# Mixture attention: rows turned in a step's last slot, a gate chain of fewer operations in the step's first half, the exponential taken of the logits, weights copied by ScalarE

### What does this kernel compute?

```python
def _gating(flat_hs, sim, gates, min_experts):
    logits = _normalize(flat_hs, -1) @ _normalize(sim, 0) - jax.nn.sigmoid(gates)
    gated = jax.nn.relu(logits)
    mask = (gated > 0).astype(gated.dtype)
    inactive = jnp.sum(mask, axis=1) == 0
    _, idx = jax.lax.top_k(logits, min_experts)
    onehot = jnp.sum(jax.nn.one_hot(idx, logits.shape[-1], dtype=gated.dtype), axis=1)
    put = inactive[:, None] & (onehot > 0)
    mask = jnp.where(put, 1.0, mask)
    masked = jnp.where(mask > 0, gated, -jnp.inf)
    return jax.nn.softmax(masked, axis=-1)
...
n1 = _layernorm(x, ln1_w, ln1_b)
rw = _gating(n1.reshape(b * t, c), smha_sim, smha_gates, MIN_ATT).reshape(b, t, -1)
q = jnp.einsum('btc,ech,bte->bth', n1, q_proj, rw)          # 8 experts, 256 -> 128; k and v likewise
...
attn = jnp.einsum('bts,bsh->bth', jax.nn.softmax(scores, axis=-1), v)
attn_out = jnp.einsum('bth,ehc,bte->btc', attn, o_proj, rw)
hs = x + attn_out
```

### What does the change do?

In the gate: the operations that made `gated`, `peak` and `shifted` are gone, two one-column memsets take their places, the exponential is taken of the logits once the second link of the chain is done (`GATE_LOGIT`), and the product behind it first raises the exponential to at least 1. In mixture attention: `turn_n` is called for sequence s+3 in the last slot of a step instead of s+2 in the first, `dot_gate` one slot earlier; VectorE runs `gate_first` and `gate_last` in the first half of its step, ahead of `sum_scale`; `guard`, `squares` and `root` move to the end of a step, one sequence further on; `keep_gate` goes from VectorE to ScalarE; GpSimd adds the first output part ahead of `add_hs`. The diff, with some context left out:

```diff
@@ -798,14 +798,13 @@
 
 
-GATE_BEFORE, GATE_STEPS = 6, 11
+GATE_LOGIT, GATE_BEFORE, GATE_STEPS = 2, 6, 11
 
 
 def gate_tiles(sb, n):
 
-    one = {f: sb(f"gate_{f}", [P, n]) for f in ("square_sum", "squared", "rnorm", "peak", "none", "total")}
-    all_ = {f: sb(f"gate_{f}", [P, n, E]) for f in ("partial", "logit", "gated", "best", "tied", "above", "key", "order",
-                                                    "active", "shifted", "exp")}
+    one = {f: sb(f"gate_{f}", [P, n]) for f in ("square_sum", "squared", "rnorm", "none", "total")}
+    all_ = {f: sb(f"gate_{f}", [P, n, E]) for f in ("partial", "logit", "best", "tied", "above", "key", "order", "active", "exp")}
     return named(n=n, **one, **all_)
 
@@ -847,7 +846,7 @@
         last = stt(T.logit[:, i, :], dots[:, i, 0:E], T.rnorm[:, i:i + 1], T.partial[:, i, :], ALU.mult, ALU.add)
     then(last)
-    ts(T.gated[:], T.logit[:], 0.0, None, ALU.max)
+    dve.memset(S.carrier[:, 1:2], 0.0)
     for i in each:
         last = dve.max(T.best[:, i, :], T.logit[:, i, :])
@@ -855,11 +854,9 @@
         stt(T.tied[:, i, :], T.logit[:, i, :], second, S.rank[:, i, :], ALU.is_ge, ALU.mult)
         ts(T.above[:, i, :], T.logit[:, i, :], second, 2.0 * E, ALU.is_gt, ALU.mult)
-    ts(T.peak[:], T.best[:, :, 0], 0.0, None, ALU.max)
     then(ts(T.none[:], T.best[:, :, 0], 0.0, None, ALU.is_le))
     then(dve.tensor_tensor(T.key[:], T.tied[:], T.above[:], ALU.add))
-    for i in each:
-        ts(T.shifted[:, i, :], T.gated[:, i, :], T.peak[:, i:i + 1], None, ALU.subtract)
+    dve.memset(S.carrier[:, 1:2], 0.0)
     for i in each:
         last = dve.max(T.order[:, i, :], T.key[:, i, :])
@@ -875,7 +872,7 @@
     then(dve.scalar_tensor_tensor(T.active[:], T.logit[:], 0.0, T.active[:], ALU.is_gt, ALU.add))
     dve.wait_ge(exp_done, index + 1)
-    then(dve.tensor_tensor(T.exp[:], T.exp[:], T.active[:], ALU.mult))
+    then(dve.scalar_tensor_tensor(T.exp[:], T.exp[:], 1.0, T.active[:], ALU.max, ALU.mult))
     then(dve.tensor_reduce(T.total[:], T.exp[:], AX.X, ALU.add))
     then(dve.reciprocal(T.total[:], T.total[:]))
@@ -1032,12 +1029,10 @@
 
                 def step(s, b):
-                    first, one, two = is_(s, 0), has(s, 1), has(s, 2)
+                    first, one, two, three = is_(s, 0), has(s, 1), has(s, 2), has(s, 3)
                     for e in range(E):
                         if one:
                             project(s + 1, 1 - b, e ^ 1)
-                        if e == 0 and two:
-                            turn_n(s + 2, b)
                         if e == 1:
                             turn_qk(s, b)
@@ -1050,14 +1045,17 @@
                         if e in (0, 2, 3, 5) and not first:
                             project_out(s - 1, {0: 1, 2: 0, 3: 2, 5: 3}[e])
-                        if e == 2 and two:
+                        if e == 1 and two:
                             dot_gate(s + 2, b)
+                        if e == E - 1 and three:
+                            turn_n(s + 3, 1 - b)
 
                 for s in range(2):
...
                 for e in range(E):
                     project(0, 0, e ^ 1)
+                turn_n(2, 0)
                 parities(pe, NS, step, 4)
                 for n in (1, 0, 2, 3):
@@ -1084,12 +1082,12 @@
                 def round_n(s, b):
                     act.wait_ge(M.tn_ready, s + 1)
-                    wait(act, M.q_odd_made, 4 * (s - 1))
+                    wait(act, M.q_even_made, 4 * (s - 1))
                     act.activation(nT[0][:, b], nT_ps, ACT.Copy).then_inc(M.nhi_ready, 1)
 
                 def gate_exp(s):
-                    act.wait_ge(M.gate_step, GATE_STEPS * s + GATE_BEFORE)
-                    act.activation(T.exp[:], T.shifted[:], ACT.Exp).then_inc(M.gate_exp, 1)
+                    act.wait_ge(M.gate_step, GATE_STEPS * s + GATE_LOGIT)
+                    act.activation(T.exp[:], T.logit[:], ACT.Exp).then_inc(M.gate_exp, 1)
 
                 def weigh_odd(s, b, e):
@@ -1138,29 +1136,35 @@
                                        ).then_inc(M.o_odd_read, 1)
 
+                def keep_gate(s, b):
+                    act.wait_ge(M.gate_ready, s + 1)
+                    wait(act, M.o_even_added, 4 * (s - 1))
+                    act.activation(rw_out[:, b, :], rw[:, b, 0, :], ACT.Copy).then_inc(M.kept, 1)
+
                 def step(s, b):
                     first, one, two, three = is_(s, 0), has(s, 1), has(s, 2), has(s, 3)
+                    if two:
+                        round_n(s + 2, b)
+                    keep_gate(s, b)
                     if three:
                         norm(s + 3, 1 - b)
-                    if two:
-                        squares(s + 2, b)
                     if one:
                         weigh_odd(s + 1, 1 - b, 1)
-                    if two:
-                        round_n(s + 2, b)
                     if not first:
                         weigh_out(s - 1, 1 - b, 1)
...
                     if one:
                         weigh_odd(s + 1, 1 - b, 3)
+                    if two:
+                        gate_exp(s + 2)
                     exps(s)
                     if not first:
                         weigh_out(s - 1, 1 - b, 2)
-                    if two:
-                        gate_exp(s + 2)
                     if one:
                         weigh_odd(s + 1, 1 - b, 5)
                     keep_p(s)
+                    if three:
+                        squares(s + 3, 1 - b)
                     if one:
                         weigh_odd(s + 1, 1 - b, 7)
@@ -1175,6 +1179,7 @@
                 for e in range(1, E, 2):
                     weigh_odd(0, 0, e)
+                squares(2, 0)
                 parities(act, NS, step, 4)
                 weigh_out(NS - 1, 1, 1)
@@ -1197,12 +1202,8 @@
                 def gate_last(s, b):
                     wait(dve, M.odd_read, 4 * (s - 1))
+                    wait(dve, M.kept, s - 1)
                     gate_after(dve, T, rw[:, b], M.gate_exp, M.gate_step, s, M.gate_ready)
-
-                def keep_gate(s, b):
-                    dve.wait_ge(M.gate_ready, s + 1)
-                    wait(dve, M.o_odd_read, 4 * (s - 1))
-                    dve.tensor_copy(rw_out[:, b, :], rw[:, b, 0, :]).then_inc(M.kept, 1)
 
                 def weigh_even(s, b, e):
@@ -1262,30 +1263,29 @@
 
                 def step(s, b):
-                    first, one, two = is_(s, 0), has(s, 1), has(s, 2)
-                    keep_gate(s, b)
+                    first, one, two, three = is_(s, 0), has(s, 1), has(s, 2), has(s, 3)
+                    if two:
+                        rest_n(s + 2, b)
                     if one:
                         weigh_even(s + 1, 1 - b, 0)
                     if two:
-                        rest_n(s + 2, b)
-                        guard(s + 2)
+                        gate_first(s + 2)
+                    row_max(s)
                     if not first:
                         weigh_out(s - 1, 1 - b, 0)
                     if one:
                         weigh_even(s + 1, 1 - b, 2)
-                    row_max(s)
                     if two:
-                        gate_first(s + 2)
+                        gate_last(s + 2, b)
                     sum_scale(s)
                     if one:
...
                     if not first:
                         weigh_out(s - 1, 1 - b, 3)
-                    if two:
-                        gate_last(s + 2, b)
-                    if not first:
                         stats(s - 1, 1 - b)
+                    if three:
+                        guard(s + 3)
                     rest_a(s)
                     if one:
@@ -1297,6 +1297,7 @@
                 for e in range(0, E, 2):
                     weigh_even(0, 0, e)
+                guard(2)
                 parities(dve, NS, step, 4)
                 weigh_out(NS - 1, 1, 0)
@@ -1346,16 +1347,18 @@
                     if three:
                         affine(s + 3, 1 - b)
-                    if two:
-                        root(s + 2)
+                    if not first:
+                        add_out(s - 1, 0)
                     if not (first or is_(s, 1)):
                         add_hs(s - 2, b)
                     if not first:
-                        for n in range(4):
+                        for n in range(1, 4):
                             add_out(s - 1, n)
                     if one:
                         for n in range(3):
                             add_odd(s + 1, 1 - b, n)
+                    if three:
+                        root(s + 3)
 
                 for s in range(2):
@@ -1363,6 +1366,7 @@
                 for n in range(3):
                     add_odd(0, 0, n)
+                root(2)
                 parities(pool, NS, step, 4)
                 add_hs(NS - 2, 0)
@@ -1614,8 +1618,8 @@
 
                 def gate_exp(p):
-                    pool.wait_ge(M.gate_step, GATE_STEPS * p + GATE_BEFORE)
```

(3 more changed lines are left out.)

### What did one profiled run look like?

One profiled execution on the slowest core, in us unless ns is written; L12 is line 12 of the kernel. 1 busy time (PEld: TensorE's weight loads), 2 busy tenths in 40 slices (PEclk: granted clock), 3 DMA queues, 4 the chain that ended last, 5 costly groups with the idle time before them and its releaser, 6 DMA issues. The chain is left out here.

```text
span 3323.6 us, 86059 instructions
## 1 busy us (share of the span) xinstructions
PE 3024.0 (91%) x26992; PEld 2619.5 (79%) x26992; DVE 2447.1 (74%) x6657; ACT 1841.4 (55%) x6739; POOL 1492.6 (45%) x1682
## 2 busy tenths in 40 slices
PE   3999999869999999999599999999979999998878
PEld 2777777658888888888499999999977777776756
DVE  5888888766666666666567777777768888887544
ACT  2777777744444444444334444444437777776534
POOL 1444444435565656656432222222214544544456
PEclk9999999979999999999899999999989999999579
DMA  5000000010000000000000000000010000000244
GB/s 198 17 13 16 13 16 13 1 53 10 9 9 8 9 9 8 9 9 9 30 14 10 13 9 12 10 9 13 4 42 17 13 16 13 16 13 1 73 131 144
DMA packets 55913, 85.93 MB, mean 26 GB/s; under 512 B 6784, under 2 KB 42625, under 8 KB 55042
## 3 DMA queue, kind: packets, MB, share of 16 engines
q1 hardware_dynamic: 47204, 65.65, 6.3%
q0 software_dynamic: 6528, 16.92, 1.4%
q10 hardware_dynamic: 2080, 2.10, 0.2%
HBM read 57.21 MB, written 28.48 MB: 26 GB/s over the span
## 5 line engine op out<-in xcount | busy, mean ns | idle before, releaser
L538 ACT ACTIVATE L_probs<-bank,L_neg_max 128x128 f32<-128x128 f32 x2048 | 722.1, 390 | 263.9 <-DVE L_neg_max L615 263.9
L538 ACT ACTIVATION_READ_ACCUMULATOR L_probs<-bank,L_neg_max 128x1 f32 x2048 | 470.1, 230 | 0.0
L621 DVE COPY L_probsT<-bank 128x512 f32<-128x512 f32 x512 | 351.7, 687 | 125.3 <-PE bank L444 122.2
L1503 ACT ACTIVATE M_inter<-bank 128x512 f32<-128x512 f32 x256 | 153.0, 598 | 435.1 <-PE bank L69 435.1
L67 PE MATMUL bank<-W_hi,M_nT_hi 128*128 128x384 f32 x1024 | 366.6, 358 | 0.3 <-DVE M_qkv L1217 0.3
L615 DVE TENSOR_REDUCE L_neg_max<-bank 128x4 f32<-128x512 f32 x512 | 327.6, 680 | 29.5 <-PE bank L435 29.5
L68 PE MATMUL bank<-W_hi,M_nT_lo 128*128 128x384 f32 x1024 | 346.4, 338 | 0.0
L69 PE MATMUL bank<-W_lo,M_nT_hi 128*128 128x384 f32 x1024 | 346.2, 338 | 0.0
L444 PE MATMUL bank<-constants,L_probs 128*128 128x128 f32 x2048 | 330.7, 284 | 15.3 <-ACT L_probs L538 7.2
L1551 DVE TENSOR_TENSOR M_inter_lo<-M_inter,M_inter_hi 128x512 fp32r<-128x512 f32 x256 | 185.0, 723 | 188.9 <-ACT M_inter_hi L1504 183.3
L67 PE MATMUL bank<-M_nT_hi,W_hi 128*128 128x256 f32 x1024 | 296.5, 290 | 0.0
(11 more groups left out here) (310 smaller groups left out, 9509.9 us busy)
## 6 DMA issues: line engine op xcount, KB each, us to landing
L_ctx_in<-in_ctx SPq DMA_DIRECT2D x64, 256.0 KB, 2.6
M_tile<-M_sorted SPq DMA_DIRECT2D x72, 130.0 KB, 2.4
raw_weights<-in_weights SPq DMA_DIRECT2D x2, 4096.0 KB, 14.2
hs<-M_hs SPq DMA_DIRECT2D x64, 128.0 KB, 1.7
M_hs<-hs SPq DMA_DIRECT2D x32, 256.0 KB, 2.7
x_all<-in_x SPq DMA_DIRECT2D x6, 1024.0 KB, 8.2
M_sorted<-M_fill SPq DMA_DIRECT2D x16, 130.0 KB, 2.4
x_all<-in_x ACTq DMA_DIRECT2D x2, 1024.0 KB, 14.4
```

The lines of the kernel that those rows point to most:

```text
L538: last = act.activation(probs[:, k % 2, i, :], score_bank[u][:, i, :], ACT.Exp, bias=neg_max[:, u, i:i + 1], scale=-1.0, accum_out=sums[:, ...
L621: dve.tensor_copy(probsT[:, k % 2], pT_ps).then_inc(pT_ready, 1)
L1503: act.activation(inter[:, e % 2], up_bank[e % 2], ACT.Gelu).then_inc(M.inter_ready, 1)
```

### What were the times without the change?

| what | value |
|---|---|
| time, median of 3 runs | 3326.18 us (3323.9 to 3332.53) |
| the profiled execution: its own time, its span | 3325.49 us, 3323.6 us |
| PE, PEld, DVE, ACT, POOL busy over the span | 91%, 79%, 74%, 55%, 45% |
| window 697 to 1620 us, mixture attention: PE, PEld busy | 846.50, 768.65 of 923.00 us |
| the same window: DVE, ACT, POOL busy | 624.64, 439.06, 542.88 us |
| the same window: granted TensorE clock, DMA share | 1.00, 0.03 |

### What happened to the run time?

Change in run time: -3.1%.

The changed kernel takes 3221.48 us (median of 4 runs, 3219.33 to 3225.79) against 3325.04 us before (median of 4 runs): 103.6 us less, a ratio of 0.9687 with a 95% interval of 0.9668 to 0.9706.

A forecast was written before the change was run, and what follows sets the result against it. TensorE was taken to bound mixture attention; removing waits of 65 to 86 us and 8 us gives 74 to 94 us, of which 76 us was expected: 3326 - 76 = 3250 us, range 3234 to 3290 us.

The forecast's parts named there:

- The second wait: Mixture attention: the output product waits for the remainder of the turned attention on VectorE; 8.2 us in nine waits, all removed.
- the first wait: Mixture attention: the attention product waits for the eviction behind the gate's exponential on ScalarE; 65 to 86 us to gain.
- a discount for new waits: Mixture attention: less slack through scores, exponential and normalization in a shorter step; 76 us expected of 74 to 94 us.
- Fewer operations on VectorE: VectorE loses three or four small operations; as it is not full, these are worth nothing by themselves.
- The feared new stall of 1.4 us a step: Mixture attention: row maximum behind the gate's first half; 90 us over 64 steps, ending near 3340 us; chance of slower 0.06.

### Why was the prediction right in its cause and too small in its size?

**What bounds the stage: right.** TensorE sets the pace of mixture attention, and the change removes its standstills. After the change its matmuls fill 816.68 of the stage's 817.00 us, its weight loads are busy for 769.03 us as against 768.65 before, and a step went from 14.42 to 12.76 us.

**The main cause: right.** The forecast was that the gate's exponential, ahead of the eviction of the turned probabilities in ScalarE's order, holds up the attention product. Moving that one operation behind the eviction in the kernel before, and nothing else, took 73.3 us off (3253.69 against 3326.98 us). That is the larger part of the 103.6 us, and the main cause of the gain: by its weight loads the attention product waited 85.9 us in the kernel before and 1.4 us in the changed one.

**The second wait: right in kind, a third of its size.** The forecast gave 8 us to the output product that waits for the remainder of the turned attention, from the matmuls' row in the waits view (8.2 us in nine waits). In the changed kernel with only the gate's second half put back ahead of that remainder, the time rose to 3246.08 us: 22.7 us of the gain went, or 26.7 us against a run of the new order taken beside it (3219.42 us). The idle time of the weight loads ahead of that product in the kernel before, 21.0 us in 51 steps, had shown it: 0.41 us a step, 26 us over 63.

**The step that failed is the sum, "65 to 86 us of the first wait and 8 us of the second", less a discount for new waits, 76 us.** The sum took the second wait at a third of its size, so that even its upper end, 94 us, lies below the 103.6 us measured; then the discount took it to near the lower end. By the idle time of the weight loads the first wait went from 1.34 to 0.08 us a step and the second from 0.41 to nothing: 79 and 26 us over 63 steps, 105 us in all.

The wait that a matmul's row shows was read as the lower end for the first wait and as the whole of the second. It is too small a measure, since a matmul's end is modelled and records overlap. In 923 us the matmuls of the stage before seemed idle for 923.00 - 846.50 = 76.50 us, after for 0.32: 76.2 us less. That this is the forecast's 76 almost to the digit is chance; the forecast came to 76 by its discount. The weight loads, with the same work on both sides, were idle for 923.00 - 768.65 = 154.35 us before and 817.00 - 769.03 = 47.97 us after: 106.4 us less. (With equal work this has to equal the 106 us by which the window shrank; what it adds is that the loss lies ahead of the two products.) The missing 30 us are in the matmul records, whose busy time, with overlaps counted once, fell from 846.50 to 816.68 us over 4696 and 4694 matmuls. Lines view of PE, 760 to 1500 us, before and then after (busy us, mean ns of one, idle before):

```profile
L67 PE MATMUL bank<-W_o_hi,M_aT_hi 128*128 128x512 f32 x204 | 94.2, 462 | 9.2 <-DVE M_aT_lo L1240 7.3
...
L1015 PE MATMUL bank<-M_qkv,M_probsT 128*128 128x128 f32 x102 | 24.9, 326 | 52.0 <-ACT M_probsT L1120 52.0
```

```profile
L67 PE MATMUL bank<-W_o_hi,M_aT_hi 128*128 128x512 f32 x231 | 101.2, 438 | 0.0
...
L1012 PE MATMUL bank<-M_qkv,M_probsT 128*128 128x128 f32 x116 | 23.0, 280 | 0.0
```

The two products that waited were each longer in the records before (462 and 326 ns) than after (438 and 280 ns), on the same operands. With four and two of them in a step that is 0.19 us, 12 us over 63 steps, and others are shorter before: by number and mean of all groups of this view, the records of a step add up to 25.32 us before and 25.25 after. So most of the 30 us is not length: the records overlapped less before, and so covered part of the time in which TensorE stood still. The section "Identifying the Most-Contended Engine" of the Trainium skill's "Perfetto Trace Analysis" says that the busy share of matmuls is a poor measure of how much TensorE has left, and names the busy share of the weight loads as one to use instead. This case agrees: the matmuls were busy for 92% before (846.50 of 923.00 us), which left 76.50 us to gain where 103.6 were gained, and are for 100% after; the weight loads went from 83% (768.65 us) to 94%.

**The discount was not needed.** The forecast kept back part of the waits, on the ground that a shorter step leaves less slack for the chain through scores, exponential and normalization. In the changed kernel the matmuls of the attention product wait once in the whole stage (1.0 us). With the exponential moved alone, in the kernel before, 14.2 us of the wait, 0.22 us a step, remained; whether a shorter step's slack is the reason was not tested. Beside the 73.3 us of that move and the 22.7 to 26.7 us of the gate's second half, some 4 to 8 us of the 103.6 are left for all the other moves together, if the parts add; none of these was tried by itself.

**Fewer operations on VectorE: right that they are worth nothing by themselves.** With the gate's old operations back in the new order the kernel took 3219.42 us, the same as the 3221.48 us of the changed kernel within the intervals, though VectorE was busy for 36 us more of 720. The copy that went to ScalarE was not tried by itself.

**The feared new stall of 1.4 us a step did not come.** The row maximum does stand behind the gate's first half now, but it also stands ahead of two weighings that it followed before. In a step of the changed kernel it starts at 1108.72 us, 0.29 us after the scores' last matmul ends by its record; in a step of the kernel before it started at 1511.92, 2.79 us after. The exponential of the scores then starts at 1109.06, and the turned probabilities are evicted only at 1112.53.

### What carries over to other kernels?

Where TensorE is the bound, size a wait by the idle time of its weight loads, in every step, and not by the wait that the matmul record shows: the two differed by 30 us of 106 here, and one wait of 0.42 us a step did not show in the matmul rows at all. A cheap operation of a side chain that waits in an engine's list ahead of one that the main chain needs can hold up the main chain: here an exponential of 0.21 us cost 73.3 us by its place. Look for it in front of each eviction that TensorE waits for, and move it before you shorten it. When a stage's idle time has a named cause that the change takes away whole, let the range reach the whole of it.

### What did the runs show of the hardware that was not expected?

An operation of VectorE on 8 columns is stretched when one of GpSimd has just begun: in these rows it ends with that operation. The product in the gate's second half takes 0.17 us in most steps of the kernel before, but 1.03 us at 1503.09, beside GpSimd's addition that starts at 1503.08 and takes 1.02 us. In a step of the changed kernel, by its timeline:

```profile
1098.62 0.73 POOL L1340 TENSOR_TENSOR M_hs_odd<-M_hs_odd,M_out_part 128x256 f32<-128x256 f32 x1 [0.21 <-ACT M_out_part L1136]
1098.67 0.70 DVE L875 SCALAR_TENSOR_TENSOR M_gate_exp<-M_gate_exp,M_gate_active 128x8 f32<-128x8 f32 x1
```

The 8-column product starts 0.05 us after GpSimd's addition and ends within 0.02 us of it. Its mean was 304 ns before, 431 ns in the changed kernel and 711 ns with the old gate operations in the new order (lines view, 760 to 1480 us), and the last two take the same time, 3221.48 and 3219.42 us. The section "Optimizing Scalar/DVE Operations" of the Trainium skill's "Perfetto Trace Analysis" says that GpSimd and VectorE share a read port of SBUF, and that an operation of VectorE that uses two ports holds it as an exclusive lock. These rows show the other direction, VectorE's operation lasting until GpSimd's ends; they would fit a lock held by GpSimd's operation, but no run here isolates it.
